# Selective scan on eight cores: skip and forward products placed between a step's turned items, first loads and first diagonals in another order

**Profiler page.** How to read it: one execution, slowest core, us unless ns; L and a number is a source line. 1 busy time by engine, 2 the same in 40 slices (tenths; PEclk the granted TensorE clock), 3 DMA queues, 4 the chain that set the end, 5 groups by cost and what they waited for, 6 DMA issues and landing times. The chain is left out here.

```text
span 2348.3 us, 71869 instructions; the slowest of 8 cores (2318.5 to 2348.3 us)
## 1 busy us (share of the span) xinstructions
PE 1945.2 (83%) x32428; PEld 1358.3 (58%) x32428; DVE 1324.5 (56%) x1281; ACT 1641.2 (70%) x2235; POOL 743.0 (32%) x415
## 2 busy tenths in 40 slices
PE   5589977662899999999999683888888888869998
PEld 3479934332677777776767561333333333348998
DVE  5576467796899999999989483000000000034675
ACT  3485456554898989887866055999999999943222
POOL 3000000001899999999999112000000000000000
PEclk8589988655999999999999895999999999987999
DMA  4000033235344434454542413000000000011221
GB/s 113 0 1 33 36 123 121 81 106 158 93 119 109 117 104 121 130 140 124 139 135 83 152 61 107 26 26 26 26 26 26 26 26 26 26 45 36 73 73 46
DMA packets 109506, 178.36 MB, mean 76 GB/s; under 512 B 13984, under 2 KB 72888, under 8 KB 106960
## 3 DMA queue, kind: packets, MB, share of 16 engines
q1 hardware_dynamic: 109200, 173.77, 25.2%
HBM read 119.92 MB, written 52.94 MB: 74 GB/s over the span
## 5 line engine op out<-in xcount | busy, mean ns | idle before, releaser
L1290 POOL TENSOR_TENSOR s_hc<-s_h,s_crep 128x768 f32<-128x768 f32 x384 | 688.3, 1841 | 35.5 <-DVE s_h L1322 35.3
L1876 ACT ACTIVATE s_probs<-s_ps 128x1536 f32<-128x1536 f32 (+1 forms) x512 | 623.5, 1374 | 22.0 <-PE s_ps L1932 21.3
L1322 DVE TENSOR_TENSOR_SCAN s_h<-s_decay,s_carry,s_ps 128x768 f32<-128x768 f32 x256 | 440.1, 1791 | 31.1 <-PE s_ps L1170 29.1
L1170 PE MATMUL s_ps<-s_diag,s_duT 128*32 128x128 f32 x13824 | 410.1, 275 | 40.6 <-DVE s_skip L1300 19.6
L1170 PEld LDWEIGHTS s_ps<-s_diag,s_duT 128*32 128x32 f32 x13824 | 380.7, 111 | 86.7 <-issue 42.9
L1266 ACT ACTIVATE s_decay<-s_delta,s_rates 128x768 f32<-128x768 f32 x384 | 358.0, 932 | 100.7 <-DVE s_h L1322 93.6
L1948 PE MATMUL s_ps<-s_probs,vaug 128*3 128x288 f32 (+7 forms) x6912 | 393.2, 337 | 0.0
L1900 DVE COPY s_y<-s_ps 128x288 f32<-128x288 f32 x64 | 29.3, 458 | 590.1 <-PE s_ps L1948 590.1
L1924 PEld LDWEIGHTS s_ps<-s_q,s_k 21*128 21x128 bf16 x3456 | 96.3, 93 | 335.4 <-ACT s_probs L1876 296.7
L1924 PE MATMUL s_ps<-s_q,s_k 21*128 21x288 bf16 (+8 forms) x3456 | 201.9, 251 | 91.8 <-ACT s_probs L1876 85.7
L1322 DVE TENSOR_TENSOR_SCAN s_h<-s_decay,s_ps 128x768 f32<-128x768 f32 x128 | 213.0, 1732 | 27.6 <-PE s_ps L1170 26.8
(11 more groups left out here) (241 smaller groups left out, 2647.6 us busy)
## 6 DMA issues: line engine op xcount, KB each, us to landing
s_delta<-delta SPq DMA_DIRECT2D x96, 384.0 KB, 4.3
expert_raw<-in_W_dram SPq DMA_DIRECT2D x16, 1024.0 KB, 7.4
s_k<-kparts SPq DMA_DIRECT2D x128, 81.0 KB
u<-s_u SPq DMA_DIRECT2D x8, 1152.0 KB, 4.6
delta<-s_big SPq DMA_DIRECT2D x8, 1152.0 KB, 4.4
duT<-xpad SPq DMA_DIRECT2D x16, 576.0 KB, 3.7
s_duT<-duT SPq DMA_DIRECT2D x24, 384.0 KB, 4.2
s_crep<-bc SPq DMA_DIRECT2D x96, 96.0 KB, 3.2
```

What stands on the lines that cost most here:

```text
L1170: last = nc.tensor.matmul(drive(n)[STRIP * s:STRIP * (s + 1), k * P:(k + 1) * P], duT[:, q % 3, k, STRIP * g:STRIP * (g + 1)], diag[:, dia ...
L1290: pool.tensor_tensor(hc[:, n % RING, :], h[:, n % RING, :], crep[:, m, :], ALU.mult).then_inc(weighted, 1)
L1322: dve.tensor_tensor_scan(h[:, n % RING, :], decay[:, n % DECAYS, :], drive(n), before, ALU.mult, ALU.add).then_inc(scanned, 1)
L1876: act.activation(probs[:, n % PROBS, :, 0:width], ps[:, at:at + UNIT_BANKS, 0:width], ACT.Exp, scale=HEAD_DIM ** -0.5).then_inc(probs_done, 1)
```

**Old kernel.**

| what | value |
|---|---|
| time, median of 3 runs | 2366.92 us (2336.01 to 2395.75) |
| profiled execution, its own time | 2350.72 us |
| profiled execution, span of the slowest core | 2348.3 us |
| span of the cores | 2318.5 to 2348.3 us |
| TensorE busy | 1945.2 us (83%) |
| ScalarE busy | 1641.2 us (70%) |
| VectorE busy | 1324.5 us (56%) |
| GpSimd busy | 743.0 us (32%), 688.3 us of it in the scan's 384 products with C, 1841 ns each |
| VectorE scans | 256 of 1791 ns and 128 of 1732 ns |
| scan stage, from its first load to its last sums | about 565 to 1316 us |

**Computes.**

```python
dA = jnp.exp(jnp.einsum('bdl,dn->bldn', delta, A))
dBu = jnp.einsum('bdl,bnl,bdl->bldn', delta, Bm, u)
# associative scan over the tokens: h = dA * h_before + dBu
y = jnp.einsum('bldn,bnl->bdl', h, Cm)
return y + D[None, :, None] * u
...
yf = mamba_branch(xz2, ...)
yb = mamba_branch(jnp.flip(xz2, -1), ...)
out = yf + jnp.flip(yb, -1)          # each branch is also multiplied by silu(z)
```

**Modification.** The skip product is issued after the drive of item 13 of its own step, the forward product after that of item 14, ahead of the step's last sums. `u`, the forward result and the gate have semaphores and load times of their own. At the stage's start the rates are loaded first; the first delta load is split so that its first group of channels comes ahead of the rest; later rows of C, the second step's delta and the third step's duT are issued during the first step. GpSimd starts its first diagonals when VectorE has built its own, ScalarE builds half of its own before the first decay and the rest behind the first two, and VectorE makes the skip matrices after the first scan.

```diff
...
         COPIES_FROM, COPIES_UNTIL = 1, 12
         FREE_ITEMS = [o for o in range(ITEMS, 2 * ITEMS)] + [o for o in range(2 * ITEMS + COPIES_UNTIL, 3 * ITEMS + 4)]
         LATE_ITEMS = [o for o in range(3 * ITEMS + 5, 4 * ITEMS)]
+        SKIP_AT, FORWARD_AT = ITEMS - 3, ITEMS - 2
         READ_AT, GATE_AT = 6, 4
 
         delta = sb("delta", [P, 2, QUAD, SPAN])
...
         ident = sb("ident", [P, P])
         skip = sb("skip", [P, DT, P])
         ps = ctx.enter_context(nc.psum_tensor("s3_ps", [P, 8, BANK], FP32))
-        diag_in, consts_in, rates_done, skip_done = sem("diag_in"), sem("consts_in"), sem("rates_done"), sem("skip_done")
+        diag_in, consts_in, rates_in, rates_done, skip_done = sem("diag_in"), sem("consts_in"), sem("rates_in"), sem("rates_done"), sem("skip_done")
 
         CLAMPED, EXPONENTIAL, NEGATIVE = 1, 2, 3
         delta_in = [sem(f"delta_in{slot}") for slot in range(2)]
         duT_in = [sem(f"duT_in{slot}") for slot in range(3)]
-        ends_in = sem("ends_in")
+        delta_first, u_in, forward_in, gate_in = sem("delta_first"), sem("u_in"), sem("forward_in"), sem("gate_in")
+        skipped, forwarded = sem("skipped"), sem("forwarded")
         rows_in = [sem(f"rows_in{m}") for m in range(QUADS)]
         diag_act, diag_dve, diag_pool, copied = sem("diag_act"), sem("diag_dve"), sem("diag_pool"), sem("copied")
         decayed, driven, scanned, carried, weighted, summed = (
...
         def diag_slot(row, m):
             return (TURNED * row + m) % SLOTS
 
-        def ends_through(q):
-            return 16 * sum(1 + 2 * d for d, _, _ in STEPS[:q + 1])
-
         def last_drive(row, m):
 
             return ROW_ITEMS * row + ITEMS * (DT - 1) + QUAD * (m + 1)
...
 
         def copies_at(n):
             q, o = divmod(n, ITEMS)
-            if q % 2 or not COPIES_FROM <= o < COPIES_UNTIL:
+            first = COPIES_FROM if q else 3
+            if q % 2 or not first <= o < COPIES_UNTIL:
                 return ()
-            return share(list(range(COPIES_FROM, COPIES_UNTIL)), o, BUILDS)
+            return share(list(range(first, COPIES_UNTIL)), o, BUILDS)
 
 
 
...
                 sp.dma_start(duT[:, q % 3, :, :], duT_dram[d, r * BLOCKS:(r + 1) * BLOCKS, :, t * P:(t + 1) * P]
                              .rearrange("k p c -> p k c")).then_inc(duT_in[q % 3], 16)
 
-            def load_delta(q, s):
+            def load_delta(q, s, groups=slice(0, QUAD)):
                 d, r, t = STEPS[q]
                 if q >= 2:
 
                     sp.wait_ge(decayed, ITEMS * (q - 1))
-                sp.dma_start(delta[STRIP * s:STRIP * (s + 1), q % 2, :, :],
-                             delta_dram[d, t].rearrange("(g c) n -> c g n", g=QUAD)[:, :, span(r)]
-                             ).then_inc(delta_in[q % 2], 16)
+                done = delta_first if q == 0 and groups.start == 0 else delta_in[q % 2]
+                sp.dma_start(delta[STRIP * s:STRIP * (s + 1), q % 2, groups, :],
+                             delta_dram[d, t].rearrange("(g c) n -> c g n", g=QUAD)[:, groups, span(r)]).then_inc(done, 16)
 
             def load_rows(row, m):
                 d, r = ROWS_OF[row]
...
             def load_u(q):
                 d, r, t = STEPS[q]
                 if q:
-                    sp.wait_ge(summed, QUADS * q)
-                sp.dma_start(u[:, :], u_dram[d, t][:, span(r)]).then_inc(ends_in, 16)
-
-            def load_ends(q):
+                    sp.wait_ge(skipped, q)
+                sp.dma_start(u[:, :], u_dram[d, t][:, span(r)]).then_inc(u_in, 16)
+
+            def load_forward(q):
                 d, r, t = STEPS[q]
-                if d:
-
-                    sp.wait_ge(sums_read, q)
-                    written = (SPANS - 1 - r) * DT + t
-                    sp.wait_ge(y_out, 16 * (written + 1))
-                    sp.dma_start(forward[:, :], ydir_dram[0, t][:, tokens_of(d, r)]).then_inc(ends_in, 16)
-                    sp.dma_start(gate[:, :], sz_dram[t * P:(t + 1) * P, tokens_of(d, r)]).then_inc(ends_in, 16)
+                first = len(STEPS) // 2
+                if q > first:
+                    sp.wait_ge(forwarded, q - first)
+                written = (SPANS - 1 - r) * DT + t
+                sp.wait_ge(y_out, 16 * (written + 1))
+                sp.dma_start(forward[:, :], ydir_dram[0, t][:, tokens_of(d, r)]).then_inc(forward_in, 16)
+
+            def load_gate(q):
+                d, r, t = STEPS[q]
+                sp.wait_ge(sums_read, q)
+                sp.dma_start(gate[:, :], sz_dram[t * P:(t + 1) * P, tokens_of(d, r)]).then_inc(gate_in, 16)
 
             def store(q):
                 d, r, t = STEPS[q]
                 sp.wait_ge(sums_read, q + 1)
                 sp.dma_start(ydir_dram[d, t][:, tokens_of(d, r)], y[:, :]).then_inc(y_out, 16)
 
+            for dst, src in ((rates[:, 0, :], w["A_cols"]), (rates[:, 1, :], w["A_b_cols"])):
+                sp.dma_start(dst, src).then_inc(rates_in, 16)
             sp.dma_start(ident[:, :], w["ident"]).then_inc(diag_in, 16)
             sp.dma_start(bT[:, :, :, :], bT_dram).then_inc(diag_in, 16)
-            for dst, src in ((rates[:, 0, :], w["A_cols"]), (rates[:, 1, :], w["A_b_cols"]), (dcol[:, :], w["m_Dcol"]),
-                             (strip_sum[:, :], w["strip_sum"])):
-                sp.dma_start(dst, src).then_inc(consts_in, 16)
             load_turned(0)
             for s in range(QUAD):
-                load_delta(0, s)
+                load_delta(0, s, slice(0, 1))
             load_rows(0, 0)
+            for s in range(QUAD):
+                load_delta(0, s, slice(1, QUAD))
+            for dst, src in ((dcol[:, :], w["m_Dcol"]), (strip_sum[:, :], w["strip_sum"])):
+                sp.dma_start(dst, src).then_inc(consts_in, 16)
             load_turned(1)
-            for m in range(1, QUADS):
-                load_rows(0, m)
-            for s in range(QUAD):
-                load_delta(1, s)
-            load_turned(2)
 
 
             for q in range(len(STEPS)):
                 for o in range(ITEMS):
                     sp.wait_ge(decayed, ITEMS * q + o + 1)
+                    if q == 0 and o in (0, 2, 4):
+                        load_rows(0, o // 2 + 1)
+                    if o in (6, 8, 10, 12) and q == 0:
+                        load_delta(1, o // 2 - 3)
+                    if o == 14 and q == 0:
+                        load_turned(2)
                     if o in (2, 4, 6, 8) and 1 <= q < len(STEPS) - 1:
                         load_delta(q + 1, o // 2 - 1)
                     if o == 10 and 1 <= q < len(STEPS) - 2:
                         load_turned(q + 2)
                     if o == 7 and q:
                         store(q - 1)
-                    if o == 9:
+                    if o == 3:
                         load_u(q)
-                    if o == 11:
-                        load_ends(q)
+                    if o == 5 and STEPS[q][0]:
+                        load_forward(q)
+                    if o == 11 and STEPS[q][0]:
+                        load_gate(q)
                     if q % DT == DT - 1 and q + 1 < len(STEPS) and o in (7, 11, 15):
                         load_rows(q // DT + 1, o // 4 - 1)
                     if q % DT == 0 and q and o == 3:
...
 
         @block.tensor
         def _(pe):
-            pe.wait_ge(skip_done, DT)
-
             def make_drive(n):
                 q, o = divmod(n, ITEMS)
                 row, t = divmod(q, DT)
...
                 if m == 0 and q:
 
                     pe.wait_ge(sums_read, q)
+                if quad == 0:
+                    pe.wait_ge(consts_in, 32)
                 pe.wait_ge(weighted, QUAD * (quad + 1))
                 for c in range(2):
                     for g in range(QUAD):
                         last = nc.tensor.matmul(ps[STRIP * g:STRIP * (g + 1), c, 0:HALF],
                                                 strip_sum[:, :], hc[:, quad % 2 * QUAD + g, c * HALF:(c + 1) * HALF],
-                                                start=(m == 0), stop=False)
-                if m == QUADS - 1:
-                    pe.wait_ge(ends_in, ends_through(q))
-                    for c in range(2):
-                        last = nc.tensor.matmul(ps[:, c, 0:HALF], skip[:, t, :], u[:, c * HALF:(c + 1) * HALF],
-                                                start=False, stop=(d == 0))
-                    if d:
-
-                        for c in range(2):
-                            last = nc.tensor.matmul(ps[:, c, 0:HALF], ident[:, :],
-                                                    forward[:, ::-1][:, c * HALF:(c + 1) * HALF],
-                                                    start=False, stop=True)
+                                                start=(m == 0), stop=(m == QUADS - 1))
                 last.then_inc(summed, 1)
+
+
+            def add_skip(q):
+                d, r, t = STEPS[q]
+                if q == 0:
+                    pe.wait_ge(skip_done, DT)
```

(49 more changed lines are left out.)

**After the run.** The edit saved 1.1% of the run time.

With the change the kernel took 2318.89 us, median of 4 runs (2313.64 to 2358.88), beside 2381.34 us for the kernel before in the same comparison. The ratio is 0.9888, with a 95% interval of 0.9863 to 0.9913. Some executions of either kernel ran with a lower clock on one die and are left out of the ratio, so the gain is read from it and not from the two medians: of the roughly 2342 us that the kernel before takes undisturbed it is 26 us (20 to 32). The change is faster, beyond its uncertainty, by 1.1%.

The account below looks back on a forecast made before the run. GpSimd was taken to bound the scan's forward half, and TensorE's order at step boundaries to hold back the backward half. 14 us there plus 4 us at the start made 18 us, about 0.8%: 2348 us, range 2320 to 2375.

Parts of the forecast that it names:

- The forward half is bound by GpSimd, and nothing comes from it: Scan, forward half: GpSimd is busy for 60.00 of 60 us, so the change gains nothing there.
- VectorE's wait for the next drive, 2.70 us at a backward boundary, goes: Backward step boundary: TensorE's skip (1.56 us) and forward (1.45 us) products precede the next drives, so VectorE's scan waits 2.70 us.
- TensorE's spare time at the turned items takes the products up: Turned items, with short drives: about 2.7 us of product work per step fills TensorE (busy 53.99 of 60 us) without waits.
- The strongest objection: Products crowd the turned stretch and sums, next drives stay late, late row loads stall the first step: 2372 us.
- A little over 1 us in each of 12 backward steps, 14 us in all: Backward half of the scan: 14 us taken back of the 21 us that GpSimd is idle in six windows.
- The first scan 4 us earlier: Stage start: VectorE builds diagonals without GpSimd, skip matrices follow the first scan, first delta group loads ahead; 4 us gained.
- The later loads stay ahead of their use: Scan stage: the later loads of crep and delta still arrive before they are needed; no size given.

**Why the forecast held in its direction and was too small.**

The kernel is faster by 1.1% (26 us) mainly because the skip and forward products no longer stand on TensorE between the last sums of a backward step and the next step's drives, but between turned items, whose drives are short. With the products moved alone the scan stage took 721.7 us instead of 742.8 us; with the start changed alone it took 735.2 us; with both it takes 714.8 us.

The forecast was 2348 us, 18 us or 0.8% off the 2366.92 us of the kernel before, with a range of 2320 to 2375 us. The measured ratio, applied to the same 2366.92 us, gives 2340 us; the measured median itself, 2318.89 us, lies 1 us below the range. In the scan stage, the 18 us that were forecast became 28.0 us: 5.3 us at the first scan (4 forecast), 16.2 us in the twelve backward steps (14), 4.2 us in the twelve forward steps (none) and 2.4 us at the end (none).

- **The forward half is bound by GpSimd, and nothing comes from it.** The bound is right: GpSimd was already busy for 60.00 of 60 us there. VectorE waited 1.1 us for TensorE at each boundary of steps 4 to 11, but GpSimd was idle for only 1.3 us in all eight of them, and with the products moved alone they became 1.6 us shorter. The first four steps, in which the pipeline fills, gained 1.5 us by the products and 2.4 us by the start when each was changed alone, 2.7 us with both. So "nothing" was 4 us too low.
- **VectorE's wait for the next drive, 2.70 us at a backward boundary, goes.** Right, though the wait was 2.1 us on the mean of all boundaries of the last eight steps. It is shown from both sides: with the products moved it is 0.1 us, and with the start changed and the products put back behind the sums it is 2.1 us again, and steps 16 to 23 take 245.0 us instead of 232.6 us.
- **TensorE's spare time at the turned items takes the products up.** Right. With the products left out the last eight steps are only 3.0 us shorter. The strongest objection, that the turned stretch would be crowded and the next drives as late as before, did not happen there; when the products were put behind items 9 and 10, VectorE's wait did come back, inside the step, and steps 16 to 23 took 242.4 us.
- **A little over 1 us in each of 12 backward steps, 14 us in all.** A little too small in sum: 16.2 us. The last eleven steps gained 1.6 us each on the mean (333.5 to 315.3 us). The forecast took two thirds of GpSimd's idle time of 21 us; about three quarters came back, as it fell from 20.2 to 4.6 us in these steps (mean of the cores). The first backward step did not gain, it got longer by 1.9 us (30.0 to 31.9 us). That step took 31.6 to 33.0 us in every kernel with the forward product moved, and 29.8 to 30.5 us in the others, the one without products among them. TensorE stands still in it inside the products of a drive, 2.79 and 1.64 us on one core, with nothing in the profile that it waits for; the cause stays open.
- **The end of the stage.** The sum had no term for it. After the last scan the chain ran through the last sums, the skip product (1.74 us), the forward product (1.45 us) and the gate product. Both products are now done before it, and the end went from 10.8 to 8.4 us.
- **The first scan 4 us earlier.** Right, a little small: 5.3 us. Nearly all of it is VectorE's diagonals, 3.78 us for six blocks instead of 7.92 us. With GpSimd let loose at the same time as VectorE and all else as changed, the five later blocks took 7.32 us instead of 3.09 us, and the first scan came 5.0 us later. Holding GpSimd back with the old order of loads was not run. The Trainium skill, "SBUF — State Buffer", section "Who interferes with whom", says that "a DVE instruction with two SBUF inputs contends with a GpSimd instruction that reads SBUF". The builds read two SBUF operands each, and the trace agrees in kind: 0.7 us for a block alone, 1.5 us beside GpSimd.
- **The later loads stay ahead of their use.** Wrong for the first few items. On one core VectorE's skip matrices waited 5.46 us for a constant and ScalarE's second decay 6.70 us for the rest of delta, so the second scan came 8.0 us after the first (6.5 us on the mean of the cores, 1.9 us before). Steps 0 to 3 were still 2.7 us shorter than before, but with GpSimd let loose, the first scan late and its loads there, they were 5.2 us shorter (115.4 against 120.6 us). Holding GpSimd back is therefore worth about 2.8 us of the stage and not 5.0 us.

What else stays open: in whole time the products moved alone gained about 14 us (two executions, no interval) and the start alone 5 us, less than the 26 us (20 to 32) of both, while their stages add up. The first load of the scan stage moves by 20 us and more between the cores of one execution, and the slowest core sets the time; the rest may be that scatter, which no run here isolates.

**What to carry to other kernels.**

When an engine runs only a few pieces ahead of its consumer, work that belongs to the end of a step should not stand between its last sums and the next step's first pieces. These two products only add to a sum, and the kernel is free to add them earlier; so look for the stretch where the pieces are short, and place such work there. Against a kernel without them, the same two products cost 0.4 us in each of the last eight steps in the turned items, 1.6 us between ordinary ones and 1.9 us behind the last sums (229.6, 232.6, 242.4 and 245.0 us). Count what follows the last piece of a stage as a term of its own, look at the first pass through a loop apart from the others, and when the first piece is brought forward, check whether the second one's inputs have landed.

**What the runs showed of the hardware.**

VectorE's scans were not slowed by GpSimd: the first one took 1.75 us while GpSimd built its diagonals in the changed kernel, and 1.75 us with GpSimd idle in the kernel that starts GpSimd at once. The scan reads one operand from PSUM. The builds from two SBUF operands went from 0.7 us to 1.5 us a block in the same company, on all eight cores of every kernel here, and GpSimd's own six blocks from 6.03 us to 8.32 us. Side by side the two engines needed 8.3 us for what one after the other takes 9.8 us (3.78 + 6.03); what was lost is that the one on the critical path ended 4 us later.

The four small skip matrices took 0.87 us with GpSimd waiting and 2.44 us when they fell beside GpSimd's work, from the same 128x128 operands.
